# Query and key transposes moved from TensorE to the DMA, scores one unit later, in a fused attention and feed-forward kernel

### Which function is being tuned?

```python
# x 16x64x512, ctx 16x64x512, float32; 32 query heads, 8 key/value heads of 128
lat = layernorm(x)
kv = concatenate([ctx, lat], axis=1)                  # 128 keys in each batch
q = rms_norm(split_heads(lat @ Wq), q_norm_w)         # 64 queries, 4 heads a group
k = rms_norm(split_heads(kv @ Wk), k_norm_w)
v = split_heads(kv @ Wv)
x = x + softmax(q @ k.T / sqrt(128)) @ v @ Wo
# feed-forward, width 1376: activations rounded to 8 bits, weights to -1, 0, 1
h = silu(bitlinear(layernorm(x), w_gate)) * bitlinear(layernorm(x), w_up)
y = x + bitlinear(h, w_down)
```

### What does the change do?

Queries and keys are normalised and split into float16 parts in their natural layout (VectorE the high part, GpSimd the low one), and SP issues DMA transposes of them, two for a unit's queries and one for its keys. The product of the two norm weights is now a row that multiplies the keys. Scores, softmax, the product with the values and the output product of a unit come one step later, the values get four buffers, and SP's loop is written out, with the transposes between the loads. The work at the end of attention and the start of the feed-forward is reordered to match. `landed(n, j, each)` is `(n - j % 2) * (each // 2) + each`.

```diff
+            def turn_q(n):
+
+                sp.wait_ge(qs_lo_done, n + 1)
+                need(sp, s_mm, n)
+                for b in range(2):
+                    sp.dma_start_transpose(qt[:, b, :, :],
+                                           qs[b * NQ:(b + 1) * NQ, :, :].rearrange("p a c -> p (a c)")).then_inc(qt_in, 16)
+
+            def turn_k(n, j):
+
+                sp.wait_ge(ks_lo_done, n + 1)
+                need(sp, s_mm, n - 1)
+                sp.dma_start_transpose(kt[:, j % 2, :, :], ks[:, :, :].rearrange("p a c -> p (a c)")).then_inc(kt_in[j % 2], 16)
...
+                if t >= 1:
+                    turn_q(t - 1)
                 if t + 2 < TILES:
                     load_ctx(t + 2)
                 if t + 3 < TILES:
                     load_x(t + 3)
                 load_w(TILES, t)
+                turn_k(t, t)
...
-            with sp.Fori(1, GROUPS - 1) as g:
-                n0 = g * TILES
-                for j in range(TILES):
-                    load_w(n0 + TILES, j)
-
-                    sp.wait_ge(abs_done, n0 + (max(j, 1) - 9))
-                    sp.dma_start(raw[:, 2 + j % 2, 0:ABS_CH],
-                                 w_ffn[:, bass.ds((n0 - TILES + j) * ABS_CH, ABS_CH)]
-                                 ).then_inc(abs_in[j % 2], 16)
-            for t in range(TURNS):
-                if t < 4:
-                    sp.wait_ge(w_lo_done, UNITS)
-                    sp.wait_ge(abs_done, ABS_N)
-                else:
-                    sp.wait_ge(t_clipped, t - 3)
-                sp.dma_start(raw[:, t % 4, :], w_ffn[:, t * TCH:(t + 1) * TCH]).then_inc(tern_in[t % 4], 16)
+            for n in range(TILES, UNITS - TILES):
+                j = n % TILES
+                turn_q(n - 1)
+                load_w(n - j + TILES, j)
+                need(sp, abs_done, n - TILES - (j > 0))
+                sp.dma_start(raw[:, 2 + j % 2, 0:ABS_CH],
+                             w_ffn[:, (n - TILES) * ABS_CH:(n - TILES + 1) * ABS_CH]).then_inc(abs_in[j % 2], 16)
+                turn_k(n, j)
+
+            def load_tern(turns):
+                for t in turns:
+                    if t < 4:
+                        sp.wait_ge(w_lo_done, UNITS)
+                        sp.wait_ge(abs_done, ABS_N)
+                    else:
+                        sp.wait_ge(t_clipped, t - 3)
+                    sp.dma_start(raw[:, t % 4, :], w_ffn[:, t * TCH:(t + 1) * TCH]).then_inc(tern_in[t % 4], 16)
+
+            load_tern(range(4))
+            for n in range(UNITS - TILES, UNITS):
+                turn_q(n - 1)
+                if n >= T_FIRST:
+                    load_tern(range(max(4, 3 * (n - T_FIRST) + 3), 3 * (n - T_FIRST) + 6))
+                turn_k(n, n)
+            turn_q(UNITS - 1)
+            load_tern(range(3 * (UNITS - T_FIRST) + 3, TURNS))
...
+            def low_k(n):
+
+                pool.wait_ge(ks_hi_done, n + 1)
+                pool.tensor_tensor(ks[:, 1, :], kn[:, :, :].rearrange("p b d -> p (b d)"), ks[:, 0, :],
+                                   ALU.subtract).then_inc(ks_lo_done, 1)
+
+            def low_q(n):
+                pool.wait_ge(qs_hi_done, n + 1)
+                pool.tensor_tensor(qs[:, 1, :], qn[:, :, :].rearrange("p h d -> p (h d)"), qs[:, 0, :],
+                                   ALU.subtract).then_inc(qs_lo_done, 1)
...
-            def high_qt(n):
-                act.wait_ge(qt_mm, n + 1)
-                act.activation(qt_hi[:, :].rearrange("p (b h t) -> p h b t", b=2, h=HPG),
-                               b_qt[:, :].rearrange("p (h b t) -> p h b t", b=2, h=HPG), ACT.Copy).then_inc(qt_hi_done, 1)
...
             def step(n, j, n0, turns=(), x_work=None):
                 peeled = isinstance(n, int)
-                if not peeled or n >= 2:
-                    high_pt(n - 2)
+                if not peeled or n >= 3:
+                    high_pt(n - 3)
                 if not peeled:
                     split_w(n0 + TILES, j)
                 elif n < TILES:
                     for m in ROUND0_SPLITS[n]:
                         split_w(m // TILES * TILES, m % TILES)
-                tern(turns[0:1])
-                if not peeled or n >= 1:
-                    high_qt(n - 1)
-                tern(turns[1:2])
+                tern(turns[0:2])
                 if peeled and n + 2 < TILES:
                     split_ctx(n + 2)
                 if not peeled or n >= 1:
                     squares_k_high_v(n, j)
-                if not peeled or n >= 2:
-                    high_ot(n - 2)
+                if not peeled or n >= 3:
+                    high_ot(n - 3)
                 if peeled and 1 <= n < TILES - 2:
                     split_lat(n + 2)
                 if x_work:
                     x_work()
-                if not peeled or n >= 1:
-                    exps(n - 1)
+                if not peeled or n >= 2:
+                    exps(n - 2)
 
                 act.wait_ge(q_mm, n + 1)
                 for h in range(HPG):
@@ -489,8 +528,6 @@
                 i.then_inc(q_sq_done, 1)
                 if peeled and n == 0:
                     split_lat(2)
-                act.wait_ge(kt_mm, n + 1)
-                act.activation(kt_hi[:, :], b_kt[:, 0:2 * P], ACT.Copy, scale=wk).then_inc(kt_hi_done, 1)
...
-            def low_qt(n):
-                dve.wait_ge(qt_hi_done, n + 1)
-                dve.tensor_tensor(qt_lo[:, :].rearrange("p (b h t) -> p h b t", b=2, h=HPG),
-                                  b_qt[:, :].rearrange("p (h b t) -> p h b t", b=2, h=HPG),
-                                  qt_hi[:, :].rearrange("p (b h t) -> p h b t", b=2, h=HPG),
-                                  ALU.subtract).then_inc(qt_lo_done, 1)
+            def norm_q(n):
+
+                dve.wait_ge(q_r_done, n + 1)
+                need(dve, qs_lo_done, n)
+                dve.tensor_tensor(qn[:, :, :], b_q[:, :].rearrange("p (h d) -> p h d", h=HPG),
+                                  q_r[:, :].rearrange("p (h o) -> p h o", o=1).to_broadcast([P, HPG, HD]),
+                                  ALU.mult).then_inc(qn_done, 1)
+                dve.wait_ge(qn_done, n + 1)
+                if not (isinstance(n, int) and n < 1):
+                    dve.wait_ge(qt_in, n * 32)
+                dve.tensor_copy(qs[:, 0, :], qn[:, :, :].rearrange("p h d -> p (h d)")).then_inc(qs_hi_done, 1)
...
-            def norm_k(n):
+            def norm_k(n, j):
                 dve.wait_ge(v_hi_done, n + 1)
                 dve.wait_ge(k_r_done, n + 1)
-                need(dve, kt_mm, n)
-                dve.tensor_tensor(kn[:, :, :], b_kv[:, :].rearrange("p (b a d) -> p b a d", b=2, a=2)[:, :, 0, :],
-                                  k_r[:, :].rearrange("p (b o) -> p b o", o=1).to_broadcast([P, 2, HD]),
-                                  ALU.mult).then_inc(kn_done, 1)
+                need(dve, ks_lo_done, n)
+                for b in range(2):
+                    dve.scalar_tensor_tensor(out=kn[:, b, :], in0=b_kv[:, 2 * b * HD:(2 * b + 1) * HD],
+                                             scalar=k_r[:, b:b + 1], in1=wrow[:, :],
+                                             op0=ALU.mult, op1=ALU.mult).then_inc(kn_done, 1)
+                dve.wait_ge(kn_done, n * 2 + 2)
+                if not (isinstance(n, int) and n < 1):
+                    dve.wait_ge(kt_in[(j - 1) % 2], landed(n - 1, j - 1, 16))
+                dve.tensor_copy(ks[:, 0, :], kn[:, :, :].rearrange("p b d -> p (b d)")).then_inc(ks_hi_done, 1)
...
             def step(n, j, early=None, mid=None, late=None):
 
                 peeled = isinstance(n, int)
-                if not peeled or n >= 2:
-                    low_pt(n - 2)
+                if not peeled or n >= 3:
+                    low_pt(n - 3)
                 if early:
                     early()
                 if not peeled or n >= 1:
-                    low_qt(n - 1)
+                    norm_q(n - 1)
                 if mid:
                     mid()
+                if not peeled or n >= 2:
+                    row_max(n - 2)
+                if not peeled or n >= 3:
+                    low_ot(n - 3)
                 if not peeled or n >= 1:
-                    row_max(n - 1)
-                if not peeled or n >= 1:
-                    norm_k(n)
-                if not peeled or n >= 2:
-                    low_ot(n - 2)
+                    norm_k(n, j)
                 if not peeled or n >= 1:
                     low_v(j)
                 if peeled and n + 2 < TILES:
                     split_lat(n + 2)
                 if peeled and n == 1:
                     split_ctx(2)
-                if not peeled or n >= 1:
-                    normalise(n - 1)
+                if not peeled or n >= 2:
+                    normalise(n - 2)
                 if late:
                     late()
-
-                dve.wait_ge(q_r_done, n + 1)
-                need(dve, qt_mm, n)
```

(232 more changed lines are left out.)

1 line of the change is left out of this document (removed).

### Where does the old version spend its time?

One profiled execution on the slowest core, in us unless ns is written; L12 is line 12 of the kernel. 1 busy time (PEld: TensorE's weight loads), 2 busy tenths in 40 slices (PEclk: granted clock), 3 DMA queues, 4 the chain that ended last, 5 costly groups with the idle time before them and its releaser, 6 DMA issues.

```text
span 793.4 us, 15799 instructions
## 1 busy us (share of the span) xinstructions
PE 776.6 (98%) x5400; PEld 675.3 (85%) x5400; DVE 536.2 (68%) x1089; ACT 534.6 (67%) x1891; POOL 175.3 (22%) x314
## 2 busy tenths in 40 slices
PE   7899999999999999999999999999999999999997
PEld 6798899988899888999888998889998889986663
DVE  6887666566666665665666666656666578888995
ACT  5766666666666666666666666666666587877885
POOL 2332212222212222122222222221222212211110
PEclk9999999999999999999999999999999999999999
DMA  6231021111011110111111111101110223220001
GB/s 248 71 117 34 28 68 52 52 43 59 28 51 51 51 51 29 48 42 60 51 39 37 51 51 51 51 17 60 51 51 26 74 92 105 82 89 1 28 26 54
DMA packets 23216, 45.12 MB, mean 57 GB/s; under 512 B 2576, under 2 KB 8848, under 8 KB 23184
## 3 DMA queue, kind: packets, MB, share of 16 engines
q1 hardware_dynamic: 23184, 44.71, 17.4%
HBM read 42.60 MB, written 2.10 MB: 56 GB/s over the span
## 4 chain that ended last, share of the span: by engine, by line
PE 92%; DVE 4%; ACT 2%; POOL 1%; DMA 1%; issue 1%; SPq 0%; DVEq 0%; ACTq 0%; POOLq 0%
PE b_q L1041 8%; PE b_o L1043 7%; PE b_kv L1041 7%; PE b_kv L1043 7%; PE b_q L1043 7%; PE b_kv L1042 7%; PE b_o L1041 7%; PE b_o L1042 7%; PE b_q L1042 7%; PE b_pt L1083 3%; PE b_qt L1091 3%; PE b_ot L1041 2%; PE b_ot L1042 2%; PE b_s L1041 2%; PE b_ot L1043 2%; PE b_o L1216 2%
## 5 line engine op out<-in xcount | busy, mean ns | idle before, releaser
L1041 PE MATMUL b_kv<-w_parts,kvt_hi 128*128 (+1 forms) x512 | 154.8, 302 | 1.2 <-DVE kvt_lo L669 1.2
L1043 PE MATMUL b_kv<-w_parts,kvt_lo 128*128 (+1 forms) x512 | 144.5, 282 | 0.0
L455 ACT ACTIVATE prob<-b_s,s_neg,wstat 128x128 f32<-128x128 f32 x256 | 114.0, 455 | 45.2 <-DVE s_neg L688 44.9
L1042 PE MATMUL b_kv<-w_parts,kvt_hi 128*128 (+1 forms) x512 | 144.3, 282 | 0.0
L1041 PE MATMUL b_o<-w_parts,ot_hi 128*128 (+1 forms) x256 | 105.4, 412 | 0.2 <-DVE ot_lo L705 0.2
L1041 PE MATMUL b_q<-w_parts,kvt_hi 128*128 (+1 forms) x256 | 105.3, 411 | 0.2 <-DVE w_parts L641 0.2
L1043 PE MATMUL b_o<-w_parts,ot_lo 128*128 (+1 forms) x256 | 100.9, 394 | 0.0
L1043 PE MATMUL b_q<-w_parts,kvt_lo 128*128 (+1 forms) x256 | 100.6, 393 | 0.0
L1042 PE MATMUL b_q<-w_parts,kvt_hi 128*128 (+1 forms) x256 | 100.2, 391 | 0.0
L1042 PE MATMUL b_o<-w_parts,ot_hi 128*128 (+1 forms) x256 | 100.2, 391 | 0.0
L429 ACT ACTIVATE pt_hi<-b_pt 128x512 fp32r<-128x512 f32 x64 | 38.3, 599 | 90.0 <-PE b_pt L1083 90.0
(11 more groups left out here) (148 smaller groups left out, 1964.5 us busy)
## 6 DMA issues: line engine op xcount, KB each, us to landing
raw<-w_attn SPq DMA_DIRECT2D x56, 320.0 KB, 2.9
raw<-w_ffn SPq DMA_DIRECT2D x48, 176.0 KB, 2.7
raw<-w_ffn SPq DMA_DIRECT2D x24, 352.0 KB, 3.5
w_raw<-w_attn SPq DMA_DIRECT2D x8, 320.0 KB, 6.9
acc<-x SPq DMA_DIRECT2D x8, 256.0 KB, 3.6
raw<-ctx_t SPq DMA_DIRECT2D x8, 256.0 KB, 3.7
y<-res SPq DMA_DIRECT2D x8, 256.0 KB, 2.0
norm_row<-norm_w SPq DMA_DIRECT2D x1, 128.0 KB, 5.0
```

The costliest lines, as they stand in the source:

```text
L455: e = act.activation(prob[:, i, :], b_s[:, i * P:(i + 1) * P], ACT.Exp, bias=s_neg[:, i:i + 1], scale=s_scale, accum_out=p_sum[:, i:i + 1])
L1041: pe.matmul(dst, hi, rhi, start=first, stop=False)
L1042: pe.matmul(dst, hi, rlo, start=False, stop=False)
L1043: return pe.matmul(dst, lo, rhi, start=False, stop=last)
```

### How fast was the old version?

| what | value |
| --- | --- |
| time, median of 3 (range) | 796.75 us (795.1 to 797.06) |
| span of the profiled execution | 793.4 us |
| TensorE matmul busy | 776.6 us (98%) |
| VectorE, ScalarE, GpSimd busy | 536.2, 534.6, 175.3 us |
| the same, from 110 to 665 us | 350.3, 365.2, 123.4 us of 555 |
| chain that ended last | TensorE 92%, VectorE 4%, ScalarE 2% |
| granted TensorE clock | 1.00 in all stages (the 2.4 GHz level) |
| a weight slice of 320 KB, issue to landing | 2.9 us (median of 56) |

### What was expected?

TensorE bounded attention before; afterwards a loop through SP's queue was to set each unit's time. 797 + 270 + 25 - 5 = 1087 us; it predicted 1085 us, 8 times in 10 between 970 and 1240 us.

### Did it help?

Slower: a run takes 54.2% more time than it did.

The changed kernel takes 1228.34 us (median of 4, 1226.29 to 1229.86) against 796.62 us (795.1 to 797.06): a ratio of 1.542, 95% interval 1.540 to 1.545. It lies inside the stated range and 143 us above the point.

What follows compares the result with a forecast made beforehand.

Steps and rivals of the forecast that it cites:

- this loop: SP's queue, each unit: slice load waits behind scores and two query transposes, yet is split that step; likeliest 16.5 us against 10.93.
- The saving: TensorE in attention: query transposes (0.44 us a unit) and key transposes (about 0.22) leave the path, at most 42 us.
- VectorE and ScalarE lose work: Both engines were to have less work; both were idle for a third of the time before; no size given.
- The loop's length at full clock: One unit, from scores around to next scores: 14.4 us at least, likeliest 16.5 us, against 10.93.
- The 6 us: End of scores to landed weight slice: 3.9 us at least, probably 6 with transposes, which no row prices.
- the middle rounds' +270 us: The 48 units of the middle rounds, each at likeliest 16.5 us against 10.93, were to add 270 us.
- The first eight units: Start of attention: these units wait likewise, for context slices, some +25 us.
- The last eight units: End of attention: these units were to save 5 us.
- The other side, 758 us: Loads land early enough after all; the 42 us stay, less a few for the deeper pipeline; faster by over 0.3%: 0.09.

### Why was the prediction right, and what was mis-sized?

- **The main cause is the order of SP's queue.** Each turn of SP first waited for TensorE's scores of the running step, issued two query transposes and only then loaded the weight slice that ScalarE had to split in that same step before it could do the squares, the values and the output copy. TensorE's output product stood behind these. With nothing changed but the loads issued ahead of the transposes, the kernel fell from 1228.3 to 775.7 us and its units in the middle rounds from 18.8 to 10.23 us. The forecast named this loop, and it is right.
- **The saving is real, and it was forecast by its steps.** TensorE's query and key transposes were put at 0.66 us a unit; with the loads moved ahead a unit takes 10.23 instead of 10.93 us. The DMA transposes, which moved 25 MB more, and GpSimd's subtractions of 1.2 and 0.7 us cost nothing in the middle rounds. The forecast also said that VectorE and ScalarE lose work; with the loads ahead ScalarE's busy time fell from 534.6 to 473.9 us, but VectorE's only from 536.2 to 534.2. Neither bounds these rounds.
- **The loop's length at full clock was sized well.** The forecast was 16.5 us: 6 from the scores to the landed slice, 3.0 for split, squares, copy and low part, 7.5 for TensorE. One turn of the changed kernel shows 5.97 (two issues of 1.19 and 1.26, then 3.3 and hand-offs), 2.80 and 10.4 us; with idle TensorE filled by 26 matmuls, so that the clock stayed up, most units took 16.65 us. The 6 us rested on a guess, since no row gave the issue time of a transpose and the rows came to 3.9 us at least; that it met 5.97 so closely is partly luck.
- **The step that was mis-sized is the middle rounds' +270 us, which took TensorE's clock as given.** They cost +369 us. The stretch of output product to next scores was priced at 7.5 us from rows at full clock, and took 10.4: after 6 us without work the granted clock was 0.50 during the output product, 5.5 us instead of 2.8. That was one of the longer turns. Through the middle rounds, from its first matmul to the start of the probability transposes, the output product took 5.3 and 4.4 us in turn, 4.85 in the mean, and 2.86 with the gap filled: 2.0 us a unit, 94 us over 47 units, of the missing 99. The run with the gap filled agrees: 18.8 us less its 16.65 for most units is 2.1 us, though its middle rounds as measured fell by 75 us only, since one unit in eight took 20 to 22 us there for a reason that stayed open. A long stall on a TensorE-bound path here cost more than its own length.
- **The first eight units were put at +25 us** for late context slices. Up to the 8th row maximum they cost 58 us: 22 before the first one and 36 to the eighth. With the loads ahead the two stretches cost +9 and -2 us, so about 7 us of the 58 belong to the rest of the change, the deeper pipeline among it, and 52 to the order: 13 before the first maximum and 39 up to the eighth. The forecast priced only the wait for context slices; the x slices and the weight slices of the next round stand behind the same transposes, and what each of them cost was not measured.
- **The last eight units were to save 5 us and cost 2.8.** Their SP turns load nothing that the same step needs, and six of the eight take 10.5 to 11.1 us in every variant of the change, the seventh 9.1. The last scores come late, 16.4 us after those before them in the changed kernel and 19.2 with the loads ahead, against 10.1 before the change. So the first seven save 3.4 us and the last costs 6.3: TensorE has little other work left there and waits three times for VectorE's steps of the unit ahead (1.45, 1.85 and 1.41 us). What holds the others near 10.6 stays open.
- **The other side, 758 us, was the right alternative and a little too low.** Had the loads been in time, it said 42 us saved less a few; that kernel took 775.7, so 21 us saved. The middle gives 33 us; the rest is taken back at the start (9 us up to the first row maximum) and from the 56th one on (9 us). A pipeline one unit deeper has to be filled and emptied there, which fits, but was not tested by itself.
- **One wait was not taken apart.** SP waits for the scores and for the low part of the queries; in one turn of the changed kernel the low part ended at 631.2 us and the scores at 631.7. The low part is itself late because VectorE normalises the queries behind the transposed probabilities, which stand behind the output product in the same loop. So a second buffer for the transposed queries would hardly have opened the loop: an estimate from these rows is 0.5 us a unit. It was not tried.

On the wait itself, the Trainium skill, page DMA: Bandwidth & Descriptors, section Anatomy of one DMA — SWDGE (gpsimd) path, states that any semaphore wait happens on the issuing sequencer before dispatch and that the DMA engines do not wait. The section treats DMAs that GpSimd issues, and these are issued by SP, but the trace agrees: the slice takes 3.3 us from issue to landing, almost as before (2.9), and its lateness is all ahead of the issue.

### What carries over to other kernels?

Before a transfer that waits is put on an in-order queue, write down for each load behind it in which step it is consumed, and from which step the wait comes; a load needed in the same step closes a loop, and its length is the whole chain once around. Issue the loads first, the waiting transfers last: here that one exchange was worth 453 us. And price a stall on the matmul engine with the clock that it gets afterwards, not with the clock of the rows before.

### What did the runs show of the hardware?

- A DMA transpose keeps SP's queue for 1.19 to 1.26 us, where a plain load before took 0.33 us; of 128x512 float16 elements it lands 2.4 us after issue, of the queries' 64x1024 2.7 us. So nearly half of it is issue time, and three per unit occupy SP for 3.7 us. The Trainium skill, page DMA: Bandwidth & Descriptors, section Issuing engines are not separate DMA queues, calls the issue time usually small relative to the DMA; for these transposes it is not.
- The plain load right behind a transpose took 0.57 us to issue instead of 0.33. In the run with the weight load ahead of the two transposes, that load took 0.33 us and the one now behind them 0.57.
- The transposes raise packets from 23,216 to 127,667, most under 512 B, and the DMA share in the middle rounds from 0.16 to 0.39 with the loads ahead; the weight slices land there in 3.2 us instead of 2.9.
- After 5.9 to 6.6 us without work TensorE ran, in turn, all twelve matmuls of an output product at half clock and seven or eight of them. With the gap cut to 3.0 to 3.8 us, by the weight load ahead of the two transposes, 15 of 47 output products ran at full clock throughout, one at half, and the others at half for five to seven of the twelve.
